# Gates and attention scores kept in PSUM instead of SBUF, in a four-stage graph network

### What does this kernel compute?

```python
# 1: a gated unit over the graph, five times
def step(h, _):
    m = jnp.einsum('nm,bmd->bnd', adj, h)
    av = jnp.concatenate([m, m], axis=-1)
    u3 = h @ u3_w.T + u3_b
    z = jax.nn.sigmoid(av @ w3_w.T + w3_b + u3)
    r = jax.nn.sigmoid(av @ w4_w.T + w4_b + u3)
    hv = jnp.tanh(av @ w5_w.T + w5_b + (r * h @ u5_w.T + u5_b))
    return ((1.0 - z) * h + z * hv, None)
# 2: two hops of adj, Theta1, bias, relu
# 3: attention over the graph
A = jnp.einsum('bnd,bmd->bnm', x @ q, x @ k) / jnp.sqrt(128)
A = jnp.exp(jnp.tanh(A / 8.0) * 8.0) * adj
out = (A / jnp.sum(A, axis=-1, keepdims=True)) @ x @ v
# 4: Chebyshev terms of the scaled Laplacian of adj
# each time: x = layernorm(x + layer(x))
```

### Which lines change?

Buffers. The gate r, the product r·h and the product z·(candidate) now lie in the second half of the unit's bank0, the gate z in its first half (over the sums that it was made from); the SBUF buffers for r and z go. Each of the VectorE instructions on them has now one operand in PSUM and one in SBUF. In the attention, tanh and exp write bank0 in place and the mask's product reads it from there; its result stays in SBUF, where the next matmuls need it.

Waits. The matmuls for z (`U w34`) add to sums in bank0 and now wait for the low part of r·h (`q_lo`) instead of r's tanh. The second block of scores (`S scores`, layer 1) now waits for the masked product instead of the tanh of the first block.

Order. The start that ranks an operation is now read from a table written into the program; the function that plays through it has other durations, and it lets some VectorE instructions without PSUM operands take turns with GpSimd. The instructions themselves, their shapes and their engines stay.

```diff
-        r_buf, z_buf = [g[:, 0, :] for g in gates], [g[:, 1, :] for g in gates]
@@ tensor
                 if op == "U w34":
-                    wait("r_tanh")
+                    wait("q_lo")
@@ S scores
                     if layer > 0:
-                        wait("s_tanh")
+                        wait("masked")
@@ scalar, vector
+                r_at = bank0[u][:, HN:N]
@@ scalar
-                    act.activation(r_buf[u][:], b0, ACT.Tanh, bias=bias[:, BR:BR + 1], scale=0.5)\
+                    act.activation(r_at, b0, ACT.Tanh, bias=bias[:, BR:BR + 1], scale=0.5)\
...
-                    copy("q_hi", q_hi[u][:], r_buf[u][:])
+                    copy("q_hi", q_hi[u][:], r_at)
...
-                    act.activation(z_buf[u][:], b0, ACT.Tanh, bias=bias[:, BZ:BZ + 1], scale=0.5)\
+                    act.activation(b0, b0, ACT.Tanh, bias=bias[:, BZ:BZ + 1], scale=0.5)\
...
-                    act.activation(e_buf[layer][u][:], pair, ACT.Tanh, scale=SCORE).then_inc(sig["s_tanh"][u], 1)
+                    act.activation(pair, pair, ACT.Tanh, scale=SCORE).then_inc(sig["s_tanh"][u], 1)
...
-                    act.activation(e_buf[layer][u][:], e_buf[layer][u][:], ACT.Exp, scale=8.0)\
+                    act.activation(pair, pair, ACT.Exp, scale=8.0)\
@@ vector
-                    dve.scalar_tensor_tensor(r_buf[u][:], r_buf[u][:], 1.0, hT[u][:], ALU.add, ALU.mult)\
+                    dve.scalar_tensor_tensor(r_at, r_at, 1.0, hT[u][:], ALU.add, ALU.mult)\
...
-                    low("q_lo", q_lo[u][:], r_buf[u][:], q_hi[u][:])
+                    low("q_lo", q_lo[u][:], r_at, q_hi[u][:])
...
-                    dve.scalar_tensor_tensor(kept[u][:], z_buf[u][:], 1.0, hT[u][:], ALU.subtract, ALU.mult)\
+                    dve.scalar_tensor_tensor(kept[u][:], b0, 1.0, hT[u][:], ALU.subtract, ALU.mult)\
...
-                    dve.scalar_tensor_tensor(v_buf[u][:], z_buf[u][:], 1.0, v_buf[u][:], ALU.add, ALU.mult)\
+                    dve.scalar_tensor_tensor(r_at, b0, 1.0, v_buf[u][:], ALU.add, ALU.mult)\
...
-                    dve.scalar_tensor_tensor(hT[u][:], kept[u][:], -0.5, v_buf[u][:], ALU.mult, ALU.add)\
+                    dve.scalar_tensor_tensor(hT[u][:], kept[u][:], -0.5, r_at, ALU.mult, ALU.add)\
...
-                    dve.tensor_tensor(e_buf[layer][u][:], e_buf[layer][u][:],
+                    dve.tensor_tensor(e_buf[layer][u][:], pair,
                                       At_f[:, layer * HC:(layer + 1) * HC, own], ALU.mult)\
@@ timetable
+def planned(nodes):
+    return {key: PLAN[name_of(key)][LIST[key[1]][1]][key[0]] if isinstance(key[0], int) else SHARED_PLAN[key[0]][key[1]]
+            for key in nodes}
...
-    begun = play(nodes, urgency, start)
+    begun = play(nodes, planned(nodes), start)
@@ play
+    port = {"dve": 0, "pool": 0}
+    shares = {key for key, (e, _, _) in nodes.items() if e == "pool" or e == "dve" and name_of(key) in SHARES_PORT}
...
+        if key in shares:
+            port[e] = free[e] - (DVE_FREES if e == "dve" else POOL_FREES)
```

More of the change, by code:

```diff
@@ L34 @@
 STAGES += [("XA", 3), ("Y", 3), ("Z", 3), ("ZT3", 3)]
-PASS, TURN = 0.109, 0.218
+PASS, TURN = 120, 232
 W = 3 * PASS
-FULL = 0.218
-COPY, BIASED, MOVE, PAIR, PAIR_MOVE = 0.264, 0.358, 0.307, 0.478, 0.520
-ELEM, PAIR_ELEM, POOLED = 0.335, 0.602, 0.687
+FULL = 224
+COPY, BIASED, MOVE, PAIR, PAIR_MOVE = 264, 358, 307, 478, 478
+ELEM, PAIR_ELEM, POOLED = 335, 600, 700
 NORM = [
     ("norm summed", "dve", ELEM, "norm_steps", "bank0"),
[L46 to L50, removed]
+    ("norm stats", "dve", 385, "norm_steps", "norm_steps"),
+    ("norm moments", "dve", 150, "norm_steps", "norm_steps"),
+    ("norm var_eps", "dve", 70, "norm_steps", "norm_steps"),
+    ("norm rstd", "pool", 670, "rstd", "norm_steps"),
+    ("norm normed", "dve", 512, "normed", "rstd"),
 ]
@@ L69 @@
 BLOCK = [
-    ("S scores", "pe", 2 * W, "bank0", "q_hi q_lo t_hi@{p} t_lo@{p} s_tanh"),
+    ("S scores", "pe", 2 * W, "bank0", "q_hi q_lo t_hi@{p} t_lo@{p} masked"),
     ("S tanh", "act", PAIR, "s_tanh", "bank0"),
@@ L74 @@
     ("S e_sum", "pool", POOLED, "e_sum", "masked"),
-    ("S sum", "pe", 8 * PASS, "bank1", "normed@{p} masked"),
+    ("S sum", "pe", 864, "bank1", "normed@{p} masked"),
 ]
@@ L101 @@
           ("R rh", "dve", ELEM, "rh", "r_tanh hT_copied"),
-          ("R q_hi", "act", MOVE, "q_hi", "rh"),
+          ("R q_hi", "act", COPY, "q_hi", "rh"),
           ("R q_lo", "dve", ELEM, "q_lo", "q_hi")],
-    "U": [("U w34", "pe", W, "bank0", "=R_w4_lo r_tanh"),
+    "U": [("U w34", "pe", W, "bank0", "=R_w4_lo q_lo"),
           ("U z_tanh", "act", BIASED, "z_tanh", "bank0"),
@@ L125 @@
           ("Y n_lo", "dve", ELEM, "n_lo", "n_hi")],
-    "Z": [("Z x", "pe", 4 * PASS, None, "t_copied m_copied"),
+    "Z": [("Z x", "pe", 432, None, "t_copied m_copied"),
           ("Z hi0", "pe", 4 * PASS, None, "=Z_x n_hi@0"),
@@ L133 @@
     "ZT3": [("Z turn", "pe", TURN, "bank0", "=Z_lo1@p hT_copied"),
-            ("norm stats", "dve", 0.404, "norm_steps", "bank0")] + NORM[2:],
+            ("norm stats", "dve", 385, "norm_steps", "bank0")] + NORM[2:],
     "G": [("G qk hi", "pe", 2 * PASS, None, "t_hi"),
@@ L140 @@
     "SL": BLOCK + [("S e_total", "pool", POOLED, "e_total", "e_sum")],
-    "O": [("O sums", "pe", 0.45, "bank0", "e_total"),
+    "O": [("O sums", "pe", 450, "bank0", "e_total"),
           ("O m", "act", COPY, "m_copied", "bank1"),
-          ("O recip", "dve", 0.10, "recip", "bank0")],
+          ("O recip", "dve", 100, "recip", "bank0")],
     "VT": [("V", "pe", 2 * FULL, "bank0", "=S_sum@p m_copied recip"),
-           ("norm summed", "dve", 0.526, "norm_steps", "bank0")] + NORM[1:] + NODES_SPLIT + X_TURNED,
+           ("norm summed", "dve", 526, "norm_steps", "bank0")] + NORM[1:] + NODES_SPLIT + X_TURNED,
@@ L146 @@
 }
 CHUNKS = range(4)
-ADJT_AT, EARLY_AT, BIASES_AT, QK_AT, LATE_AT = (4.1, 4.8, 5.5, 6.3), 8.4, 10.0, 10.6, 18.0
-ARRIVES = {"X0 n_hi": (3.3, 7.0), "X0 t_hi": (9.2, 9.9), "X0 hT": (9.1, 9.8)}
+ADJT_AT, EARLY_AT, BIASES_AT, QK_AT, LATE_AT = (4700, 6900, 7700, 8300), 11400, 12200, 12400, 19500
+ARRIVES = {"X0 n_hi": (3700, 9700), "X0 t_hi": (12300, 12700), "X0 hT": (12300, 12700)}
 SHARED = {}
 for c in CHUNKS:
-    SHARED["adjT hi", c] = ("act", 0.52, [], ADJT_AT[c])
-    SHARED["adjT lo", c] = ("dve", 0.60, [("adjT hi", c)], 0.0)
@@ L156 @@
[L156 to L164, removed]
-for c in CHUNKS:
[L166 to L178, removed]
@@ L179 @@
-for c in CHUNKS:
[L180 to L184, removed]
+    SHARED["adjT hi", c] = ("act", 520, [], ADJT_AT[c])
+    SHARED["adjT lo", c] = ("dve", 600, [("adjT hi", c)], 0)
+SHARED["w sums", 0] = ("dve", 750, [], EARLY_AT)
@@ new lines @@
+SHARED["w hi", 0] = ("act", 413, [("w sums", 0)], 0)
+SHARED["w lo", 0] = ("dve", 470, [("w hi", 0)], 0)
+SHARED["u hi", 0] = ("act", 400, [], EARLY_AT)
+SHARED["u lo", 0] = ("dve", 400, [("u hi", 0)], 0)
+SHARED["biases", 0] = ("dve", 400, [], BIASES_AT)
+SHARED["qk", 0] = ("pe", 430, [], QK_AT)
+SHARED["qk hi", 0] = ("act", 160, [("qk", 0)], 0)
+SHARED["qk lo", 0] = ("dve", 250, [("qk hi", 0)], 0)
+for c in CHUNKS:
+    SHARED["adj hi", c] = ("act", 520, [], LATE_AT)
+    SHARED["adj lo", c] = ("pool", 1420, [("adj hi", c)], 0)
+    SHARED["diagonal", c] = ("pool", 660, [("adj lo", c)], 0)
+    SHARED["degree", c] = ("dve", 600, [("diagonal", c)], 0)
@@ new lines @@
+SHARED["weights a", 0] = ("pool", 2400, [], LATE_AT)
+SHARED["weights b", 0] = ("pool", 1500, [("weights a", 0)], 0)
+SHARED["positive", 0] = ("dve", 100, [("degree", c) for c in CHUNKS], 0)
+SHARED["safe a", 0] = ("dve", 150, [("positive", 0)], 0)
+SHARED["safe b", 0] = ("dve", 100, [("safe a", 0)], 0)
+SHARED["pow", 0] = ("pool", 1000, [("safe b", 0)], 0)
+SHARED["dinv", 0] = ("dve", 100, [("pow", 0)], 0)
+SHARED["dinv row", 0] = ("dma", 5500, [("dinv", 0)], 0)
+SHARED["negative", 0] = ("dve", 100, [("dinv", 0)], 0)
@@ L187 @@
+for c in CHUNKS:
+    SHARED["lap rows", c] = ("pool", 1550, [("dinv row", 0)], 0)
+    SHARED["lap diagonal", c] = ("pool", 640, [("lap rows", c)], 0)
+    SHARED["lap scaled", c] = ("act", 610, [("lap diagonal", c), ("negative", 0)], 0)
+    SHARED["lap hi", c] = ("act", 520, [("lap scaled", c)], 0)
+    SHARED["lap lo", c] = ("pool", 1330, [("lap hi", c)], 0)
 SHARED_FOR = {
@@ L202 @@
 HOP = {
[L203 to L207, removed]
-}
[L211 to L221, removed]
[19 rows of a table removed]
[L241 to L244, removed]
-}
@@ L246 @@
[L246 to L251, removed]
+    "pe": {"pe": 0, "act": 197, "dve": 196, "pool": 250, "dma": 0},
@@ new lines @@
+    "act": {"pe": 270, "act": 153, "dve": 152, "pool": 170, "dma": 0},
+    "dve": {"pe": 250, "act": 128, "dve": 127, "pool": 155, "dma": 0},
+    "pool": {"pe": 320, "act": 130, "dve": 60, "pool": 60, "dma": 0},
+    "dma": {"pe": 900, "act": 900, "dve": 900, "pool": 900, "dma": 0},
+}
+SHARES_PORT = {
```

(69 more changed lines are left out.)

### Where does the old version spend its time?

One profiled execution on the slowest core, in us unless ns is written; L12 is line 12 of the kernel. 1 busy time (PEld: TensorE's weight loads), 2 busy tenths in 40 slices (PEclk: granted clock), 3 DMA queues, 4 the chain that ended last, 5 costly groups with the idle time before them and its releaser, 6 DMA issues.

```text
span 158.4 us, 2933 instructions; the slowest of 8 cores (157.0 to 158.4 us)
## 1 busy us (share of the span) xinstructions
PE 141.0 (89%) x1034; PEld 132.3 (84%) x1034; DVE 122.0 (77%) x327; ACT 92.6 (58%) x229; POOL 71.7 (45%) x89
## 2 busy tenths in 40 slices
PE   7499998998999992998899989999988997999970
PEld 7398987897999991997899989999966985999950
DVE  0479899999998999887998998566586984485334
ACT  3457596785677856668877482534592683235220
POOL 1006059966751379945540150630089178254112
PEclk9959999999999999579999999999999999999999
DMA  4999500000000410000000000000000000000101
GB/s 134 236 276 243 225 0 4 0 4 0 0 0 1 48 23 2 0 0 4 0 2 0 4 2 0 0 4 0 0 0 0 2 4 0 0 4 0 66 0 66
DMA packets 3134, 5.36 MB, mean 34 GB/s; under 512 B 560, under 2 KB 1200, under 8 KB 3120
## 3 DMA queue, kind: packets, MB, share of 16 engines
q1 hardware_dynamic: 3120, 5.18, 12.0%
HBM read 4.66 MB, written 0.53 MB: 33 GB/s over the span
## 4 chain that ended last, share of the span: by engine, by line
PE 48%; DVE 34%; issue 5%; ACT 4%; DMA 3%; POOL 2%; SPq 1%; POOLq 0%; DVEq 0%; ACTq 0%
PE bank L577 6%; PE bank L578 6%; PE bank L584 6%; DVE hT L944 6%; DVE v_buf L939 4%; PE bank L551 4%; PE bank L561 4%; DMA At_f<-adjT 3%; PE bank L556 3%; DVE x_nat L983 3%; DVE gates L927 3%; PE bank L557 3%; DVE q_lo L907 3%; DVE kept L934 2%; PE bank L636 2%
## 5 line engine op out<-in xcount | busy, mean ns | idle before, releaser
L1077 POOL TENSOR_TENSOR rstd<-rstd,neg_half 128x2 f32<-128x2 f32 x16 | 12.2, 766 | 38.8 <-DVE rstd L978 38.6
L1073 POOL TENSOR_TENSOR t_lo<-hT,t_hi 128x256 fp32r<-128x256 f32 x16 | 13.1, 822 | 20.6 <-ACT t_hi L764 20.6
L577 PE MATMUL bank<-adjT_hi,n_hi 128*128 128x256 f32 x64 | 17.1, 289 | 0.0
L578 PE MATMUL bank<-adjT_lo,n_hi 128*128 128x256 f32 x64 | 16.9, 286 | 0.0
L551 PE MATMUL bank<-ident,hT 128*128 128x128 f32 x56 | 11.1, 286 | 4.3 <-DVE hT L944 4.0
L944 DVE SCALAR_TENSOR_TENSOR hT<-kept,v_buf 128x256 f32<-128x256 f32 x20 | 13.9, 702 | 1.0
L584 PE MATMUL bank<-adjT_hi,n_lo 128*128 128x256 f32 x64 | 13.4, 291 | 0.0
L907 DVE TENSOR_TENSOR n_lo<-bank,n_hi 128x256 fp32r<-128x256 f32 x24 | 9.9, 417 | 4.0 <-ACT n_hi L764 3.9
L927 DVE SCALAR_TENSOR_TENSOR gates<-gates,hT 128x256 f32<-128x256 f32 x20 | 12.0, 608 | 1.2 <-ACT gates L781 1.2
L561 PE MATMUL bank<-m_lo,w_hi 128*128 128x256 f32 x40 | 12.2, 315 | 0.8 <-DVE m_lo L907 0.8
L764 ACT ACTIVATE n_hi<-bank 128x256 fp32r<-128x256 f32 x24 | 9.0, 380 | 6.6 <-PE bank L667 5.4
(11 more groups left out here) (152 smaller groups left out, 506.8 us busy)
## 6 DMA issues: line engine op xcount, KB each, us to landing
At_f<-adjT SPq DMA_DIRECT2D x4, 256.0 KB, 5.4
A_f<-adj SPq DMA_DIRECT2D x1, 1024.0 KB, 12.0
late_raw<-late_w SPq DMA_DIRECT2D x1, 576.0 KB, 12.7
x_in<-x SPq DMA_DIRECT2D x2, 256.0 KB, 4.8
early_raw<-early_w SPq DMA_DIRECT2D x1, 512.0 KB, 7.9
xT_in<-xT SPq DMA_DIRECT2D x2, 256.0 KB, 8.3
out<-x_nat SPq DMA_DIRECT2D x4, 128.0 KB, 1.7
dinv_row<-dinv_scratch SPq DMA_DIRECT2D x1, 256.0 KB, 4.3
```

Of the source, the lines that this page charges most:

```text
L577: pe.matmul(b1, n_hi[k][:, c, :], mat_hi[:, c, own], start=start and c == 0, stop=False)
L578: pe.matmul(b1, n_hi[k][:, c, :], mat_lo[:, c, own], start=False, stop=False)
```

### How long did it take before?

| | before |
|---|---|
| median of 3 runs | 160.51 us (160.37 to 161.12) |
| the profiled execution, its span | 158.4 us, the slowest of 8 cores (157.0 to 158.4) |
| PE busy | 141.0 us (89%), 1034 matmuls |
| VectorE busy | 122.0 us (77%), 327 instructions |
| ScalarE busy | 92.6 us (58%), 229 instructions |
| GpSimd busy | 71.7 us (45%), 89 instructions |
| chain that ended last, by engine | PE 48%, DVE 34%, issue 5%, ACT 4%, DMA 3%, POOL 2% |

### Faster or slower?

New time over old: 0.944, so faster.

| | before | after |
|---|---|---|
| median | 160.79 us | 151.65 us (151.51 to 151.84) |
| ratio to before, 95% interval | | 0.944 (0.940 to 0.948) |
| span of the profiled execution | 158.4 us | 150.0 us |
| VectorE busy | 122.0 us | 103.0 us |
| GpSimd busy | 71.7 us | 65.6 us |

The kernel is 5.6% faster, within the range and 0.65 us from the predicted 151.0 us. The times of kernels are medians of fast runs: in some executions the cores of one die get a lower clock (0.83 against 0.98 in one that took 161.4 us, where the median of its kernel's fast runs is 148.0), and these are not counted.

The account below looks back on a forecast made before the run. VectorE bounds the gated layer, then TensorE: 3.94 to 3.5 us over 20 unit-steps gives about 9 us; with some from the clock, less mostly hidden waits, 9.5 us in all, so 151.0 us, range 146.5 to 156.0.

Parts of the forecast that it names:

- main mechanism: Gated layer: VectorE's all-SBUF instructions stall against GpSimd; a PSUM operand avoids it, 18 us less VectorE work over 20 unit-steps.
- the engine that it named as the next limit: Gated layer: TensorE's 29 matmuls or transposes at 0.12 us cap the fall at 3.94 to 3.5 us per unit-step, about 9 us.
- The step on the clock: Around 65 us the clock fell to half; a fuller TensorE should hold it, giving some time on top, unsized.
- The pace of VectorE: Gated layer: VectorE sets the pace, its seven instructions making 3.83 us of the 3.94 us observed per unit-step.
- z's later start: Gated layer: z's matmuls now start after q_lo; the interleaved units hide most of the delay.
- warning of about 165 us: If dependency chains set the pace, later z costs some 4 us, attention's wait a little over 1 us; slower 0.06.
- The prediction's 9.5 us: Whole kernel: total gain expected, mostly before layer two.
- The attention: Second scores wait for exp and mask, mostly hidden by interleaved units; little of the gain falls here.

Follow-up runs that it names:

- another order: Order by the old scheduling function, told the two later waits: kernel before with buffers in SBUF 180.3 us, kernel after with buffers in PSUM 166.9 us.

### Why was the prediction right, and where steps of it missed?

The forecast was 151.0 us (146.5 to 156.0) for a kernel that then took 151.65 us against 160.79 us. Its main mechanism holds, and so does the engine that it named as the next limit. The step on the clock failed, the new order and the later start had no term in its sum, and that the total came so near is luck in part: between the first and the last r gate (the tanh that makes the gate r) the profiled cores gained 10.3 us where about 9 were forecast, the later start took 2.1 us away, and the clock, which was to add some, added next to nothing.

**The main cause: VectorE no longer waits behind GpSimd.** The forecast read the long means of VectorE's gate instructions (0.53 to 0.70 us, where the same size with a bank operand took 0.41 to 0.42 us) as stalls against GpSimd. Shown in three ways. In the trace before, a product of 1.51 us began 0.25 us into a GpSimd subtraction and ended 0.28 us after it; in the trace after, three products ran at 0.41 to 0.43 us inside such subtractions. With GpSimd's large instructions cut short and the gates left in SBUF, the same VectorE groups fell to 433 to 448 ns and the kernel from 160.2 to 148.0 us; the same cut in the kernel after gave only 2.3 us. And at one and the same order of work the buffers in PSUM, with their two later waits, take 12.9 us off (164.6 to 151.65 us), at another order 13.4 us (180.3 to 166.9 us).

The Trainium skill states this rule on its page "SBUF — State Buffer", section "Who interferes with whom": a VectorE instruction with two SBUF inputs contends with a GpSimd instruction that reads SBUF, and one with at most one SBUF input, outside the two-port modes, does not. Both traces agree: 622 ns with two SBUF inputs and 423 ns with one, for the product of z and the state.

**How far the time follows: TensorE comes next.** The forecast let the 3.94 us per unit-step (one step of the gated layer for one of the four units) fall to TensorE's 29 matmuls at 0.12 us, 3.5 us at best. Measured: 3.40 us. In its full stretches TensorE does 111 matmuls in 13 us, without a gap, and is the limit there. That 29 matmuls at this pace (0.117 us each) also make 3.40 us is partly chance: between the first and the last r gate the trace has 501 matmuls, 26.4 and not 29 per unit-step, and they took 0.129 us each, because one stretch is slow. The gated layer gave 10.3 us of VectorE's 19 us of busy time less, not all of it, as argued.

**The pace of VectorE, a step that came out right by a sum that was not.** The forecast added seven mean durations to 3.83 us and set them beside the 3.94 us per unit-step. But VectorE's instructions overlap in the listing: in the trace after they are listed at 0.41 to 0.42 us and start 0.33 us after one another (27.01, 27.35, 27.68, 28.01 us). The sum counts 0.08 us too much for each and leaves out the other work of the engine. What does show that VectorE set the pace is the stretch from 28 to 41 us, busy for 12.9 of 13 us with 25 instructions, and 11.4 us with 33 after. It set the pace for a part of the layer only: of the chain of waits of the kernel before, some 70% lies on VectorE from 16 to 63 us, but from 64 to 91 us some 69% lies on TensorE's matmuls.

**The clock: a step that failed.** The forecast expected some of the half-speed stretch around 65 us back, as a fuller TensorE would hold the clock. Hardly any came: the mean granted clock of the slowest core was 0.967 before and 0.972 after, and 54 to 67 us still ran at 0.87 (0.83 before), the same weight matmul still at 0.21 us there (0.12 us just ahead of it). Before, TensorE had paused 1.6 and 1.5 us for VectorE's new state, at 61 and 63 us, and then ran at half speed. These pauses are gone. In the kernel after TensorE is full up to 56.7 us, pauses 1.8 us for ScalarE instead, and falls to half speed 1 us after that pause. The chain of waits of the kernel after, from 45 to 62 us (start us, us, what):

```profile
45.93 5.81 DMA dinv_row<-dinv_scratch
...
51.80 1.56 POOL A_f L1125
53.37 1.39 POOL t_lo L1145 x2
54.75 0.58 POOL A_f L1130
55.35 0.73 ACT A_f L818
56.11 0.60 ACT lapT_hi L822
...
58.91 0.12 PE bank L626
...
59.77 0.21 PE bank L626
```

The waits in it (in brackets the engine's idle time and what ended it):

```profile
51.80 1.56 POOL L1125 TENSOR_TENSOR A_f<-At_f,dinv_row 128x512 f32<-128x512 f32 x1 [7.54 <-DMA dinv_row<-dinv_scratch]
...
55.35 0.73 ACT L818 ACTIVATE A_f<-A_f,deg 128x512 f32<-128x512 f32 x1 [2.22 <-POOL A_f L1130]
...
58.52 0.39 PE L625 MATMUL bank<-m_hi,w_hi 128*128 128x256 f32 x1 [1.76 <-ACT m_hi L834]
```

`A_f` becomes the graph's Laplacian, which a later layer needs; GpSimd and ScalarE prepare it beside the gated layer. In the new order ScalarE has the scaling of `A_f` ahead of four gate activations and of the copy `m_hi` that TensorE needs next; in the kernel before three of the four stood ahead of it. ScalarE waits 2.2 us for GpSimd, which gets the transferred row at 51.8 us and then works 3.5 us on the Laplacian's rows, two low parts of the turned state and the diagonal. While GpSimd itself idled 7.5 us, TensorE lost nothing: from 45 to 51.5 us it did 57 matmuls at the full clock. With GpSimd's large instructions cut short in this kernel the row came later still:

```profile
52.68 0.19 POOL L1125 TENSOR_TENSOR A_f<-At_f,dinv_row 128x1 f32<-128x1 f32 x1 [8.99 <-DMA dinv_row<-dinv_scratch]
...
53.31 0.72 ACT L818 ACTIVATE A_f<-A_f,deg 128x512 f32<-128x512 f32 x1 [0.23 <-POOL A_f L1128]
```

But ScalarE waited only 0.2 us, TensorE did not pause, the clock of the stretch was 1.00 and TensorE did 110 matmuls in it instead of 82, some 3.3 us of its work; this covers the 2.3 us that the cut still gave. How long GpSimd waits goes by the order more than by the pace of the gated layer. In the new order eight low parts stand ahead of the Laplacian's rows in its queue, and with the buffers left in SBUF, at 4.03 us per unit-step, it idled 8.9 us for the same transfer. In the old order ten stand ahead, and it idled 1.9 us, or 3.8 us with its large instructions cut short, when the layer ran about as quickly as in the kernel after (62.9 us from the first to the last r gate, 64.6 us in the kernel after).

**The order and the later z: left out of the sum.** The forecast said that interleaving hides most of z's later start, and put no price on the new order of the queues. The kernel before in the order of the kernel after took 164.6 us, 4.4 us more than in its own (160.2 us). By this path the buffers give 13 us, about 4 us go back for the order, and 9 us stay. Another path splits the same 9 us otherwise: with the buffers in PSUM and the old order kept as far as the new waits allow, the kernel took 154.7 us, some 5.5 us less than before, and the new table took off 3.1 us more. So the order has no price of its own: it cost 4.4 us with the buffers in SBUF and gained 3.1 us, against the kept order, with them in PSUM. The forecast's warning of about 165 us, if each step's chain of dependencies set the pace, did not come true. What the later wait for z costs by itself was not parted from the order made for it: in exactly the old order the engines would wait for each other in a ring. VectorE's 8.2 us of idle time for z does not give it either: in the same order with z's old wait and the buffers in SBUF it was 7.1 us. The prediction's 9.5 us came near because it capped the gain at TensorE's pace, while it priced neither the order nor the wait.

**The start: a small loss not forecast.** The first r gate comes later, at 16.9 to 20.2 us on the eight cores, against 15.8 to 16.7 us. In the new order TensorE's product of the attention's weights stands ahead of the first gates' matmuls, and it waits for its transfer (it starts at 14.57 us on the profiled core, after 0.51 us of idle time for it; up to 3.0 us on another core). That is a part of the loss: on three cores TensorE did not wait for this transfer, and the first r gate still came at 17.2 to 17.9 us. What delays it there was not parted.

**The attention: as forecast, near nothing.** From the last r gate to the end it is 67.3 us before and 67.1 us after, although TensorE now waits 1.7 us for masked products ahead of the scores.

### What carries over to other kernels?

An elementwise group whose mean lies far above its median is worth laying beside GpSimd's instructions in time; an operand kept in PSUM can take VectorE out of GpSimd's way without moving any work. Size such a gain by the engine that becomes full next, not by the busy time removed. And rework the queues' order with it: here the same buffers gave 154.7, 151.65 or 166.9 us, and the poorest of these orders turned the gain into a loss. Look at an idle stretch of an engine for what stands behind it in the queue: here TensorE stayed full during 7.5 us of GpSimd's, and paused behind 2.2 us of ScalarE's.

### What did the runs show of the hardware?

- In the stalls looked at, VectorE's instruction lasted to the end of GpSimd's and not a share longer: one that began 0.25 us into a subtraction took 1.51 us, one that began 0.55 us into another took 1.18 us, and both ended 0.27 to 0.28 us after it. The second (VectorE, then GpSimd):

```profile
30.11 1.18 DVE L944 SCALAR_TENSOR_TENSOR hT<-kept,v_buf 128x256 f32<-128x256 f32 x1
...
29.56 1.46 POOL L1024 TENSOR_TENSOR adj_lo<-A_f,adj_hi 128x512 fp32r<-128x512 f32 x1
```

- GpSimd loses as well, less: its 128x256 subtraction for the turned state averaged 783 to 822 ns in the three orders with the buffers in SBUF and 732 to 743 ns in the three with them in PSUM.
- Elementwise f32 work of 128x256 with one PSUM operand (415 to 431 ns) is as quick on VectorE as undisturbed work on SBUF (medians of 422 to 426 ns before), also where it writes PSUM.
- ScalarE gained a little by PSUM: r's tanh went from a median of 474 to 449 ns, exp over 128x512 from 623 to 629 ns on average to 585 ns. With the buffers left in SBUF both stayed long in two other orders (473 to 476 and 630 to 632 ns).
